# A depthwise convolution on TensorE: products over 4 taps x 32 channels in four column strips, with the rows shifted through DRAM

**Trace summary.** One profiled execution on the slowest core, in us unless ns is written; L12 is line 12 of the kernel. 1 busy time (PEld: TensorE's weight loads), 2 busy tenths in 40 slices (PEclk: granted clock), 3 DMA queues, 4 the chain that ended last, 5 costly groups with the idle time before them and its releaser, 6 DMA issues. The chain is left out here.

```text
span 665.8 us, 11087 instructions; the slowest of 8 cores (656.1 to 665.8 us)
## 1 busy us (share of the span) xinstructions
PE 579.7 (87%) x3088; PEld 466.8 (70%) x3088; DVE 547.6 (82%) x671; ACT 437.7 (66%) x969; POOL 486.5 (73%) x227
## 2 busy tenths in 40 slices
PE   2797999798999996999998767989878697999997
PEld 0476888687887765887767656666546386888986
DVE  5282578989898999999989999997898488898764
ACT  1136677888777889779688778685763344383744
POOL 0004978699989989999999999999897274144133
PEclk9996888688889999999999776868778779999999
DMA  8885700001430000330000149100073264423011
GB/s 242 255 255 153 262 1 2 0 2 57 138 94 17 1 16 1 98 126 33 17 15 3 33 141 294 57 1 17 0 229 119 64 171 130 124 76 93 1 64 64
DMA packets 25854, 57.70 MB, mean 87 GB/s; under 512 B 4065, under 2 KB 6529, under 8 KB 25794
## 3 DMA queue, kind: packets, MB, share of 16 engines
q1 hardware_dynamic: 25506, 56.82, 27.8%
q10 hardware_dynamic: 288, 0.18, 0.1%
HBM read 50.55 MB, written 6.44 MB: 86 GB/s over the span
## 5 line engine op out<-in xcount | busy, mean ns | idle before, releaser
L886 POOL TENSOR_TENSOR dbu<-du,bc 128x1024 f32<-128x1024 f32 x128 | 299.3, 2367 | 72.6 <-DMA bc<-b_scratch 58.6
L559 ACT ACTIVATE dA<-dt,c_small 128x256 f32<-128x256 f32 x512 | 212.1, 462 | 62.2 <-DVE hC L746 59.4
L829 DVE TENSOR_TENSOR_SCAN dA<-dA,dbu 128x512 f32<-128x512 f32 x144 | 169.1, 1212 | 4.6 <-ACT dA L559 4.6
L829 DVE TENSOR_TENSOR_SCAN hS<-dA,dbu 128x512 f32<-128x512 f32 x112 | 130.3, 1205 | 18.2 <-ACT dA L559 16.4
L897 POOL TENSOR_TENSOR hS<-hS,bc 128x1024 f32<-128x1024 f32 x56 | 132.6, 2367 | 12.5 <-DVE hS L829 12.5
L389 PE MATMUL Y<-c_ident,hC 128*128 128x128 f32 x576 | 85.8, 305 | 17.0 <-DVE hC L746 17.0
L746 DVE TENSOR_TENSOR hC<-dA,bc 128x1024 f32<-128x1024 f32 x72 | 88.2, 1224 | 14.4 <-DVE dA L829 13.5
L389 PEld LDWEIGHTS Y<-c_ident,hC 128*128 128x128 f32 x576 | 75.9, 158 | 27.7 <-issue 25.9
L462 PE MATMUL side<-sh_tile,sh_weights 128*128 128x256 f32 x256 | 68.3, 424 | 7.4 <-PEq L1816 3.6
L389 PE MATMUL Y<-c_ident,hS 128*128 128x128 f32 x448 | 67.2, 304 | 7.2 <-POOL hS L897 7.2
L443 PE MATMUL side<-sh_weights,sh_tile 128*128 128x256 f32 x256 | 70.0, 421 | 0.0
(11 more groups left out here) (188 smaller groups left out, 808.3 us busy)
## 6 DMA issues: line engine op xcount, KB each, us to landing
bc<-b_scratch SPq DMA_DIRECT2D x32, 512.0 KB, 4.0
ada<-in_adaT SPq DMA_DIRECT2D x8, 512.0 KB, 11.3
sh_tile<-in_x SPq DMA_DIRECT2D x7, 512.0 KB, 9.6
sh_weights<-in_inT SPq DMA_DIRECT2D x6, 512.0 KB, 10.0
c_out_w<-in_outT SPq DMA_DIRECT2D x1, 2048.0 KB, 21.0
o_scratch<-oS SPq DMA_DIRECT2D x8, 256.0 KB, 2.0
c_conv_w<-in_filmW SPq DMA_DIRECT2D x1, 2048.0 KB, 12.6
sh_weights<-in_filmW SPq DMA_DIRECT2D x1, 2048.0 KB, 18.5
```

Of the source, the lines that this page charges most:

```text
L559: last = act.activation(dA[:, q % A_RING, e, :], dt[j % 2][:, e, :], ACT.Exp, scale=C["A"][:, 2 * j + e, n:n + 1])
L829: dve.tensor_tensor_scan(out.rearrange("p e t -> p (e t)"), dA[:, q % A_RING, :, :].rearrange("p e t -> p (e t)"), dbu[(q // 2) % B_RING][ ...
L886: gps.tensor_tensor(dbu[p % B_RING][:, :, :, :], du[j % 2][:, :, :].unsqueeze(1).broadcast_to([P, 2, 2, GT]), bc[:, 0, n:n + 2, :].unsquee ...
```

**Timings so far.**

| | before |
|---|---|
| median of 3 executions | 670.42 us (670.05 to 670.43) |
| profiled execution, its own time | 667.31 us |
| span of its slowest core (core 0) | 665.8 us, granted clock 0.879 |
| PE busy / PEld busy | 579.7 us (87%) / 466.8 us (70%) |
| DVE busy | 547.6 us (82%) |
| POOL busy | 486.5 us (73%) |
| ACT busy | 437.7 us (66%) |
| DMA moved | 57.70 MB in 25854 packets |

**Task.**

```python
xn = layernorm(x) * (1 + scale) + shift              # scale, shift, gate from cond_2048
x_in, z = split(xn @ in_proj_w.T)                    # 2 x 1024 channels
u = silu(depthwise_conv(x_in, conv_w, 4 taps, causal) + conv_b)   # each channel by itself
dt_r, B, C = split(u @ x_proj_w.T)                   # 64, 16, 16
dt = softplus(dt_r @ dt_proj_w.T + dt_proj_b)
h[t] = h[t-1] * exp(dt[t] * A) + dt[t] * u[t] * B[t]  # 16 states for each channel
y = sum_n h * C + u * D_param
x = x + gate * ((y * silu(z)) @ out_proj_w.T)
# layer 1: emb_out = silu(cond) @ film_emb_W ..., attention, x + h
```

**Patch.** The convolution of groups 1 to 3 takes its contraction over 4 taps x 32 channels. The tile of one block goes to a scratch in DRAM and comes back four times, shifted by one column each, so that partition 32 t + h of `taps` holds channel h of each strip of 32 channels, shifted by t. One product with a 128 x 32 matrix then gives 32 channels, and four of them fill the four column strips of a tile; nothing is added up across products. The weights `W["conv"]` are 128 x 32 rather than 128 x 128 for each product and are made by one VectorE instruction. The freed space had held half of `film_emb_W` late in the kernel, which now comes in two halves through `W["in"]`, the second after the first is used. The slots of `CV`, `FM` and `FT` are moved; some semaphores are merged so that the new ones fit.

```diff
     ("Z", 1, 0, [0, 0, 1, 2]),
-    ("CV", 1, 1, [0, 0, 1, 2]),
+    ("CV", 1, 1, [5, 5]),
     ("XI", 2, 1, [3, 5, 6, 8]),
     ("DT", 1, 0, [8]),
     ("O", 0, -1, [9, 9, 9, 9, 10, 10, 10, 10]),
-    ("CV", 2, 1, [11, 11, 11, 14]),
+    ("CV", 2, 1, [20, 20]),
     ("Z", 2, 0, [18, 19, 19, 20]),
     ("XI", 3, 1, [21, 21, 22, 22]),
     ("DT", 2, 0, [24]),
     ("O", 1, -1, [26, 26, 26, 26, 27, 27, 27, 27]),
-    ("CV", 3, 1, [28, 28, 29, 29]),
+    ("CV", 3, 1, [34, 34]),
     ("Z", 3, 0, [34, 35, 35, 36]),
     ("XN", 0, 2, [39]),
     ("DT", 3, 0, [39]),
@@ -92,7 +92,7 @@
     ("XN", 1, 2, [44]),
     ("XI", 0, 2, [46, 46, 47, 48]),
     ("DT", 0, 1, [49]),
-    ("CV", 0, 2, [53, 53, 54, 54]),
+    ("CV", 0, 2, [57, 57]),
     ("Z", 0, 1, [53, 54, 55, 55]),
...
-    ("FM", 0, 0, [28, 30, 32, 36, 38, 41, 43, 45]),
-    ("FT", 1, 0, [50]),
+    ("FM", 0, 0, [28, 28, 29, 29, 38, 39, 40, 41]),
+    ("FT", 1, 0, [46]),
...
     ("XI", 1, 1, [0, 0, 0, 0]),
     ("Z", 0, 0, [0, 0, 0, 0]),
-    ("CV", 0, 1, [0, 0, 0, 0]),
+    ("CV", 0, 1, [12, 12]),
 ]
-HEAD_SLOTS = {("Z", 1, 0): [9, 10, 11, 12], ("CV", 1, 1): [9, 10, 11, 12], ("CV", 2, 1): [15, 15, 16, 16]}
-HEAD_BURSTS = [(6, [("Z", 0, 0), ("CV", 0, 1)]), (14, [("Z", 1, 0), ("CV", 1, 1)])]
+HEAD_SLOTS = {("Z", 1, 0): [9, 10, 11, 12], ("CV", 1, 1): [15, 15]}
+HEAD_BURSTS = [(6, [("Z", 0, 0)]), (16, [("Z", 1, 0), ("CV", 0, 1), ("CV", 1, 1)])]
 
 BANKS = 3
-PARTS = {"Z": 4, "O": 8, "XI": 4, "CV": 4, "XP": 4, "DT": 1, "XN": 1, "FM": 8, "FT": 1}
+PARTS = {"Z": 4, "O": 8, "XI": 4, "CV": 2, "XP": 4, "DT": 1, "XN": 1, "FM": 8, "FT": 1}
...
+    taps = sb("taps", [P, P // TR, 2, GB, TAPS - 1 + P])
...
+        def shift(sp, own, j):
+
+            n = (own - 1) * 4 + j
+            row = 2 * GB * (TAPS - 1 + P)
+            sp_wait(sp, xin_done, own * 4 + (j + 1))
+            sp.dma_start(io["c"][j % 2], xin[j % 2][:, :, :, :].rearrange("p e b t -> p (e b t)")).then_inc(rows_stored, 16)
+            sp_wait(sp, filled["CV"], own * 4 + j)
+            sp_wait(sp, rows_stored, 16 * (n + 1))
+            for t in range(TAPS):
+                sp.dma_start(taps[TR * t:TR * (t + 1), :, :, :, :].rearrange("h c e b t -> h c (e b t)")[:, :, 0:row - TAPS + 1],
+                             io["c"][j % 2].rearrange("(c h) i -> h c i", h=TR)[:, :, t:t + row - TAPS + 1]).then_inc(taps_in, 16)
+
         def body(g, at):
             ge, gp, gq = g + 2, g + 1, g - 1
+            if at == 0:
+                shift(sp, 1, 0)
+            if at >= 0 and inside(at, 1):
+                shift(sp, gp, 1)
...
             if at == NG - 1:
                 sp_wait(sp, filled["CV"], NG * 4)
                 sp_wait(sp, filled["XI"], NG * 4)
-                film = io["filmW"].rearrange("(k p) n -> p k n", p=P)
-                sp.dma_start(W["conv"][:, :, :, :].rearrange("p e t c -> p (e t c)").rearrange("p (k n) -> p k n", n=2 * D), film[:, 0:4, :]).then_inc(film_in, 16)
-                sp.dma_start(W["in"][:, :, 0:DI], film[:, 4:8, :]).then_inc(film_in, 16)
+                film_v4 = io["filmW"].rearrange("(k p) n -> p k n", p=P)
+                sp.dma_start(W["in"][:, :, 0:DI], film_v4[:, 0:4, :]).then_inc(film_in, 16)
...
+            if at >= 0 and inside(at, 1):
+                shift(sp, gp, 2)
             if inside(at, -1):
-                for b in range(GB):
-                    keep(sp, gq, b)
+                keep(sp, gq, 0)
+            if at >= 0 and inside(at, 1):
+                shift(sp, gp, 3)
+            if at == NG - 1:
+                sp_wait(sp, film_half, 1)
+                sp.dma_start(W["in"][:, :, 0:DI], film_v4[:, 4:8, :]).then_inc(film_in, 16)
+            if inside(at, -1):
+                keep(sp, gq, 1)
...
                 load_b(sp, gp, 0)
                 load_b(sp, gp, 1)
+                if at >= 0 and inside(at, 2):
+                    shift(sp, ge, 0)
                 load_c(sp, gp, 0)
...
-                if part == 0:
-                    pe.wait_ge(film_in, 32)
-                chunk = W["in"][:, part - 4, 0:DI] if part >= 4 else W["conv"][:, 2 * part:2 * part + 2, :, :].rearrange("p e t c -> p (e t c)")
+                if part % 4 == 0:
+                    pe.wait_ge(film_in, 16 * (part // 4 + 1))
+                chunk = W["in"][:, part % 4, 0:DI]
                 for n in range(4):
                     last = pe.matmul(out[TR * n:TR * (n + 1), 0:2 * P], C["cT"][:, part, :], chunk[:, 2 * n * P:2 * (n + 1) * P],
                                      start=(part == 0), stop=(part == KC - 1))
+                if part == 3:
+                    last.then_inc(film_half, 1)
...
             elif kind == "CV":
                 if part == 0:
-                    wait(pe, xin_done, own * 4 + (j + 1))
-                e = 2 * j + half
-                for t in two:
-                    last = pe.matmul(out[:, half * GT:(half + 1) * GT].rearrange("p (b t) -> p b t", b=GB),
-                                     W["conv"][:, e, t, :], xin[j % 2][:, half, :, t:t + P], start=(t == 0), stop=(t == TAPS - 1))
+                    wait(pe, taps_in, 16 * TAPS * ((own - 1) * 4 + (j + 1)))
+                for c in range(P // TR):
+                    last = pe.matmul(out[TR * c:TR * (c + 1), part * GT:(part + 1) * GT].rearrange("p (b t) -> p b t", b=GB),
+                                     W["conv"][:, 2 * j + part, c, :], taps[:, c, part, :, 0:P], start=True, stop=True)
...
             elif kind == "XI":
-                wait(act, filled["CV"], own * 4 + (j - 1))
+                if own == 0 or own == 1 and j < 2:
+                    wait(act, filled["CV"], own * 4 + (j - 1))
+                else:
+                    wait(act, rows_stored, 16 * ((own - 1) * 4 + (j - 1)))
...
-        for e in range(KI):
-            for t in range(TAPS):
-                dve.tensor_scalar(W["conv"][:, e, t, :], C["ident"][:, :], C["cw"][:, e, t:t + 1], None, ALU.mult)
+        dve.tensor_tensor(W["conv"][:, :, :, :].rearrange("p e c m -> p (e c) m"),
+                          C["cwb"].rearrange("p e c -> p (e c)").unsqueeze(2).broadcast_to([P, KI * TAPS, TR]),
+                          C["unit"].broadcast_to([P, KI * TAPS, TR]), ALU.mult)
...
+        i[L0 + "conv_w"].reshape(KI * P // TR, TR, TAPS).transpose(2, 1, 0).reshape(P, -1),
+        np.tile(np.eye(TR, dtype=np.float32), (TAPS, 1))], axis=1)
...
+    io["c"] = nc.dram_tensor("c_scratch", (2, P, 2 * GB * (TAPS - 1 + P)), F32, kind="Internal").ap()
```

More of the change, by code:

```diff
@@ L222, in mamba @@
         sem(n) for n in ("init_done", "dA_ready", "dbu_ready", "scan_done", "hcD_done", "hcP_done", "yD_done", "yP_done"))
-    bn_done, stats_done, lnv_done, rstd_done, neg_done, nmr_done, xhat_done = (
-        sem(n) for n in ("bn_done", "stats_done", "lnv_done", "rstd_done", "neg_done", "nmr_done", "xhat_done"))
+    bn_done, stats_done, lnv_neg_done, rstd_done, nmr_done, xhat_done = (
+        sem(n) for n in ("bn_done", "stats_done", "lnv_neg_done", "rstd_done", "nmr_done", "xhat_done"))
     filled = {k: sem("filled_" + k) for k in PARTS if k not in ("XN", "FT")}
@@ L232, in mamba @@
         sem(n) for n in ("xin_done", "u_done", "xd_done", "dt_done", "zs_done", "og_done"))
-    tap_done = sem("tap_done")
-    abs_done, exp_done, log_done = (sem(n) for n in ("abs_done", "exp_done", "log_done"))
+    tap_done, rows_stored, taps_in, film_half = (sem(n) for n in ("tap_done", "rows_stored", "taps_in", "film_half"))
+    soft_step = sem("soft_step")
     du_done, dtc_done, uD_done, dmm_done, yz_done, yt_done, yzf_done = (
@@ L622, in softplus @@
                 wait(act, dt_done, own * 4 + j)
-                act.activation(tmp[:, :], src[:, :], ACT.Abs).then_inc(abs_done, 1)
+                act.activation(tmp[:, :], src[:, :], ACT.Abs).then_inc(soft_step, 1)
             elif step == 1:
-                wait(act, abs_done, own * 4 + (j + 1))
-                act.activation(tmp[:, :], tmp[:, :], ACT.Exp, scale=-1.0).then_inc(exp_done, 1)
-            else:
-                wait(act, exp_done, own * 4 + (j + 1))
-                act.activation(tmp[:, :], tmp[:, :], ACT.Ln, bias=1.0).then_inc(log_done, 1)
+                wait(act, soft_step, (own * 4 + j) * 3 + 1)
+                act.activation(tmp[:, :], tmp[:, :], ACT.Exp, scale=-1.0).then_inc(soft_step, 1)
+            else:
+                wait(act, soft_step, (own * 4 + j) * 3 + 2)
+                act.activation(tmp[:, :], tmp[:, :], ACT.Ln, bias=1.0).then_inc(soft_step, 1)
         def copy_dt(j, src, own):
@@ L688, in beside @@
                     wait(act, stats_done, g + 1)
-                    act.activation(lnv[:, :], mv[:, :, 1], ACT.Ln, bias=C["eps"][:, 0:1]).then_inc(lnv_done, 1)
-                    wait(act, lnv_done, g + 1)
+                    act.activation(lnv[:, :], mv[:, :, 1], ACT.Ln, bias=C["eps"][:, 0:1]).then_inc(lnv_neg_done, 1)
+                    wait(act, lnv_neg_done, g * 2 + 1)
```

(14 more changed lines are left out.)

**Estimate beforehand.** The prediction took GpSimd (POOL) to pace the scan, with TensorE savings won back only as its idle time. 7 + 2 - 2 = 7 us faster gave about 663 us, between 654 and 675.

**Effect.** The edit cost 3.3% of the run time.

The changed kernel is slower: 692.66 us median (687.64 to 694.53, six executions) against 670.76 us for the kernel before on the same chip, a ratio of 1.0332 with a 95% interval of 1.0292 to 1.0371. The forecast was 663 us.

What follows compares the result with a forecast made beforehand.

Steps and rivals of the forecast that it cites:

- GpSimd (POOL) paces the scan, so TensorE time is won back only as its idle time: In the scan POOL, not TensorE, sets the pace; work taken from TensorE returns only as POOL idle time, about 25 us.
- Strips run beside one another; 35 us off TensorE: Convolution on TensorE: four 32-column strips run together, a 16-pass block falls from 4.3 to about 1.4 us, 35 over 12 blocks.
- 7 us back in group 0, 2 in group 1, from shorter waits for VectorE's du: DT products come earlier: 7 us back of 13.8 idle between 70 and 172 us, 2 of 5.6 between 172 and 284.
- From there on little: Scan after 284 us: little POOL idle time is expected back.
- The trip costs 2 us, a stall for block 0's rows: DMA queue of B and C: next group's block 0 taps, asked for about slot 54, needed at 57, stall 2 us.
- The way to the other side, 677 us: late taps and a lower clock: Late taps stop TensorE, ScalarE, scan about 5 us in two or three groups; TensorE clock 0.8, not 0.95; slower: chance 0.20.

**Why the prediction was wrong.**

**What caused the loss.** The trip through DRAM made two engines wait. (The scan runs through 4 groups of sequences, each in 4 blocks of channels, so it has 16 blocks.) First, the shifts stand ahead of the last quarter of group 0's C rows in a DMA queue that is worked in order; the load was issued at 93.9 instead of 70.8 us and VectorE stood 13.7 us for it. Second, TensorE, which also works in order, stood 18.8 us before the convolutions until the shifted rows had landed. With the C load put ahead of the shifts and the products reading resident data instead of the shifted rows (so that the result is not the convolution), while the trip's bytes were still moved, the kernel took 669.6 us against 696.5 us for the changed kernel on the same chip, and 668.5 us for the kernel before. The 27 us are waiting, not traffic.

**Point by point.**

- *GpSimd (POOL) paces the scan, so TensorE time is won back only as its idle time.* Held: its products take the same time (298.9 us for the input `dbu`, 299.3 before), and the loss shows as its idle time, for instance 9.8 us from 284 to 395 us instead of 0.4.
- *Strips run beside one another; 35 us off TensorE.* Held: 192 passes fell from 51.8 to 18.4 us, 0.096 us each where 0.084 was forecast. The Trainium skill, TensorEngine Tiling (Array Packing), Tiling Modes, says that a tiling of 128 x 32 makes four tiles that work independently. The trace agrees: 18.4 us of busy time for passes of 0.52 us each, 99 us if they had stood one behind the other (before: 51.8 of 80 us).
- *7 us back in group 0, 2 in group 1, from shorter waits for VectorE's du.* In group 0 near in size only without the trip: block 0 fell from 31.0 to 27.8 us, and with the trip taken out blocks 0 to 3 together gave 5.2 us (group 1: 0.8). The kernel before reached the same 27.8 us in a profile in which TensorE was granted its full clock there. In the changed kernel as it is POOL's waits for du fell from 12.3 to 5.4 us between 60 and 250 us, but over the whole span they rose from 14.0 to 17.6 us.
- *From there on little.* A miss: even without the trip, groups 2 and 3 took 4.1 and 5.3 us more than before, and with the trip made but nobody waiting for it 4.4 and 4.6. In group 3 TensorE waits for the second half of the FiLM weights (4.2 us on one core), since both halves now go through one buffer and the second is loaded only after the first is used; the forecast left this out, though the diff shows it. What that wait costs is not shown: no run took it away, and the changed kernel itself, with 2.1 to 4.3 us of it, took 25.5 to 28.0 us for the block in which it falls, 25.5 to 28.6 before. In group 2, in all three runs in which no product waits for the trip, block 0 took 1.1 to 1.3 us more and block 2 1.6 to 2.9. The clock does not explain group 2: two cores of the kernel before, granted 0.87 and 0.89 there, took 107.0 and 107.1 us, and cores granted 0.88 to 0.91 with nobody waiting took 110.1 to 112.6. The moved slots are the likely cause, but no run put them back.
- *The trip costs 2 us, a stall for block 0's rows.* This is the step that failed. The forecast named the queue, then read its low DMA share (0.07 to 0.16) as room; it left out the stretch from 70 to 100 us, with a share of 0.34, in which the first two trips and the late C load stand. A share tells what is moved, not what stands behind a wait. Instead of 2 us the cost was some 21 us of scan (472.6 us with the trip as it is, 451.1 with nobody waiting): 13 us in block 1 of group 0, where the late C rows and the waits for the shifted rows (the taps) overlap, and in groups 1 and 2 together 10.5 us (118.1 and 115.2 against 111.4 and 111.4), while group 3 differs by 1.8 us the other way.
- *The way to the other side, 677 us: late taps and a lower clock.* The late taps were one of the two waits. The granted clock did fall, from 0.95 to 0.90 in the stretch from 172 to 284 us, but it is not what cost the 22 us. Of the two runs on one chip, take the cores granted 0.73 to 0.76 from 110 to 176 us and 0.88 to 0.91 from there to 295 us: block 1 of group 0 took 41.8 to 44.9 us in the changed kernel and 30.9 to 31.8 with both waits gone, and group 1 116.4 to 118.6 and 109.9 to 111.5. (From 90 to 110 us these cores were granted 0.55 to 0.60 and 0.71 to 0.76; the lower clock is where TensorE waited.) The late C rows were not in the forecast.

**What fell on the way.** That holding the C load back until slot 12 costs 10 us by itself is not so: the kernel before with that hold alone showed a wait of 5.0 us, or some 7 us by an estimate for the lower clock of its other profile. The rest of the 13.7 us came with the trip's own delay and with the slower landing beside its loads. And an earlier trip for block 0 did not help: its wait of 2.9 us went, and that of block 1 grew from 2.3 to 4.0 us, as block 1's store still stood behind the loads of C rows in the queue and was issued at 184.5 us, 4 us after its buffer had come free.

One trip is two transfers, one after the other, and neither has one duration: in the changed kernel's profile the stores of 262 KB to the scratch landed in 2.2 us at least, 4.5 in the median and 12.1 at most, the last with a load of 2 MB under way, and the loads of 260 KB in 3.3, 4.9 and 7.8 us.

**What to carry to other kernels.**

Before a transfer is put into a queue that works in order, write down what each of its waits holds up behind it, and when that was issued before: a queue whose transfers fill a third of the DMA engines' time can still hold the load that the next engine needs. Time taken from an engine off the critical path is worth at most the idle time of the one that paces; a round trip that this engine then waits for can cost more than that, here some 21 us. Two waits that overlap show little when one is taken away (here 5.4 and 0.4 us of the block that lost most, 12.5 when both went), so take them away together before judging either.

**What the runs showed of the hardware beyond that.**

Where TensorE stood waiting, its granted clock was lower. From 90 to 110 us (length, PE busy, granted clock, DMA share, GB/s), first the kernel before, core 0, then the changed kernel, core 6:

```profile
90.00:110.00 20.00, 19.64 (x95) 0.81 0.00 1
```

```profile
90.00:110.00 20.00, 8.64 (x55) 0.55 0.69 173
```

TensorE is busy 8.6 of 20 us where it waits, and is granted 0.55 of its full speed of 2.4 GHz on average, so close to its lower level, 1.2 GHz, for most of that time. On the eight cores it was 0.55 to 0.66, against 0.81 on all eight before.

It also differs between executions of nearly equal kernels: in the profile of the kernel before with its C load held back the same stretch was granted 1.00, the upper level, with TensorE busy 16.2 us. There the scan took 439.8 us instead of 449.4, with 8.7 us of the difference in groups 0 and 1, although a load came later. So neither totals nor blocks can be compared over such a difference of clock; who waits for whom, and for how long, can still be read.
